# A perceiver block on one core: feed-forward residual added on TensorE, expert shares brought by DMA, and new turn lists for two streams

## The edit

- Block 1: the residual and the bias b2 of the feed-forward part are added in PSUM by two more matmuls per tile (`zT` against the identity, a row of ones against b2), in place of an addition on VectorE and the preparation on GpSimd. The normalisations `nm1` and `nm2` and the copies of the transposed probabilities go from VectorE to ScalarE. The last normalisation is written as two fused operations per tile.
- Change of layout: each group leaves by itself, in smaller transfers, and the last eight are issued by ScalarE.
- First norm of block 2: the root mean square of the normalised row is worked out from its variance, so that no squares are formed, and `R` is written after the input of the transposes.
- Block 2: the 8 `dense` matmuls before `lout` go.
- Block 3: the shares go to DRAM once, and come back by DMA as full 128-row tiles, two pairs per transfer, into two buffers per stream. The fourth matmul of each pair, `c3`, `cmid` and the splitting go; the gate product alternates between two PSUM banks, so that it waits for the Silu of two steps ago.
- Both strings of turns are others.

```diff
-XTURNS = "AABAAABAABAABBAAABAABABAABABBBABBBBBABABABBABB"
+XTURNS = "AABAABABBABAAAAAABABABABAABABBAABBBABBBABABBBB"
...
-TURNS = ("AABAAABABABABBABAAABAABBAABABABABABBABAABAAAAAABAABABABBBBABAABAABABBABAAAABABABABABABABAABAABAA"
-         "BBABBABABABABABABABABABBABBBAABAAABBABBAABABABBABABBAABABABABBBBABAABAAABABAABBAABAABAABABABBABB"
-         "BBBBBAAABBBBABBABAABABBAABABABBBABBBABBABBBBAAABBABBAA")
+TURNS = ("AABAABAABAABBAABABABAABBAABAABABBAABAABBAAAAAAABBABABAABBABABAABABABAABAABABABBBABABABABAABAABAB"
+         "ABBABAAABBAABAABABABABABABABABABABABABAAABBBBBBBBBABAAABBABBABBBBBABABBBAABAAABAABABABBBABBAABBA"
+         "BBBABAABABBBAABABABAAABBBAABAABAABBBABABBBABBAABBBABAB")
...
+        PER = 2
+        NSH = NPAIR // PER
+        cf = [carve(work[g])((GW,), E) for g in range(NG)]
+        shares = nc.dram_tensor("shares", (NG, 2, NPAIR * GW), F32, kind="Internal").ap()
+        share = [[stage[pr * NU + 1][:, b * PER * GW:(b + 1) * PER * GW] for b in range(2)] for pr in range(2)]
...
+        def home(g, a, s2):
+
+            p0 = s2 * T + a * NJ + g * GT
+            return (X[p0:p0 + GT, :].rearrange("j (t d) -> j t d", d=D),
+                    gcols(x_mid, g)[a * S + s2:(a + 1) * S:2, :].rearrange("t (j d) -> j t d", d=D))
...
             for pr in range(2):
-                half = slice(pr * NT * D, (pr + 1) * NT * D)
-                sp.wait_ge(x_done[pr], NU)
-                sp.dma_start(x_mid[:, half], XA[:, half]).then_inc(x_out, 16)
-                sp.wait_ge(x_out, 16 * (pr + 1))
-                for a in range(NA):
-                    for s2 in range(2):
-                        p0 = s2 * T + a * NJ + pr * NT
-                        sp.dma_start(X[p0:p0 + NT, :].rearrange("j (t d) -> j t d", d=D),
-                                     x_mid[a * S + s2:(a + 1) * S:2, half].rearrange("t (j d) -> j t d", d=D)).then_inc(x_home, 16)
+                for u in range(NU):
+                    g = pr * NU + u
+                    sp.wait_ge(x_done[pr], u + 1)
+                    sp.dma_start(gcols(x_mid, g), gcols(XA, g)).then_inc(x_out[u], 16)
+                for u in range(NU):
+                    sp.wait_ge(x_out[u], 16 * (pr + 1))
+                    for a in range(NA):
+                        for s2 in range(2 - pr):
+                            sp.dma_start(*home(pr * NU + u, a, s2)).then_inc(x_home, 16)
...
+            def load_shares(pr, k):
+
+                u, q = divmod(k, NSH)
+                for b in range(2):
+                    sp.dma_start(share[pr][k % 2][b * EI:(b + 1) * EI, :],
+                                 shares[pr * NU + u, b:b + 1, q * PER * GW:(q + 1) * PER * GW].partition_broadcast(EI)).then_inc(
+                                     share_in[pr][k % 2], 16)
+
             for kind, l, pr in STEPS:
+                if kind == "ec":
+                    sp.wait_ge(e_cf, (pr + 1) * NU)
+                    for u in range(NU):
+                        g = pr * NU + u
+                        for b in range(2):
+                            sp.dma_start(shares[g, b:b + 1, :].rearrange("o (p t) -> (o p) t", t=GW),
+                                         cf[g][b:E:2, :]).then_inc(e_home, 16)
+                    sp.wait_ge(e_home, 16 * 2 * NU * (pr + 1))
+                    for k in range(2):
+                        load_shares(pr, k)
+                if kind in ("x0", "x1") and l >= 0 and l % PER == PER - 1:
+                    k = int(kind[1]) * NSH + l // PER + 2
+                    if k < NU * NSH:
+                        sp.wait_ge(x_a[pr], nth(kind, l) + 1)
+                        load_shares(pr, k)
...
-                                last = pe.matmul(banks[bank + (2 - 2 * u)][:, jj * D:(jj + 1) * D],
+                                pe.matmul(banks[bank + (2 - 2 * u)][:, jj * D:(jj + 1) * D],
                                                  hT[g][:, c, jj * D:(jj + 1) * D],
-                                                 w2_sb[:, c, :], start=(c == 0), stop=(c == FFC - 1))
+                                                 w2_sb[:, c, :], start=(c == 0), stop=False)
+                            pe.matmul(banks[bank + (2 - 2 * u)][:, jj * D:(jj + 1) * D], zT[g][:, jj * D:(jj + 1) * D],
+                                      ident[:, :], start=False, stop=False)
+                            last = pe.matmul(banks[bank + (2 - 2 * u)][:, jj * D:(jj + 1) * D], ones[:, :],
+                                             rowv[0:1, B2, :], start=False, stop=True)
                         last.then_inc(ff_out[pr], 1)
...
                     elif kind == "lout":
-                        if u == 0:
-                            dense(banks[bank + 2], 8)
                         pe.wait_ge(l_inv, pi + 1)
                         from_lanes(b1, pr, u).then_inc(l_omm[u], 1)
...
-                        x0, x1, x2, x3 = (banks[4 * pr + k] for k in range(4))
...
                             pe.wait_ge(e_cf, (pr + 1) * NU)
-                        else:
-                            pe.wait_ge(x_silu[pr], n)
+                        elif n >= 2:
+                            pe.wait_ge(x_silu[pr], n - 1)
...
-                        pe.matmul(x0, weg_sb[:, w, :], yT[g][:, :], start=True, stop=True).then_inc(x_gate[pr], 1)
+                        pe.matmul(banks[4 * pr + 2 * (n % 2)], weg_sb[:, w, :], yT[g][:, :], start=True, stop=True).then_inc(x_gate[pr], 1)
...
                         if p >= 0:
-                            if p == 0:
-                                pe.wait_ge(e_c3, g + 1)
-                                pe.wait_ge(e_mid, g + 1)
                             pe.wait_ge(x_a[pr], n)
-                            pe.matmul(x2, spread[:, p * P:(p + 1) * P], c3[g], start=True, stop=True).then_inc(x_comb[pr], 1)
                             if p == 0 and u > 0:
                                 pe.wait_ge(e_xo[pr], u)
                             pe.matmul(x3, wed_sb[:, (p - 1) % (NPAIR + 1), :], act_a[pr], start=(p == 0), stop=False,
...
+                if kind[0] == "c" and kind[1] != "r" and 1 <= int(kind[1:]) <= NT:
+                    m = int(kind[1:]) - 1
+                    act.wait_ge(a_tr[pr], 2 * NU + m + 1)
+                    copy(pcT[:, m, :], banks[bank + 2][:, 0:2 * P]).then_inc(at_pT[pr], 1)
+                for u in range(NU):
+                    g = pr * NU + u
+                    if kind in ("nm1", "nm2"):
+                        act.wait_ge(a_rstd[pr], int(kind[2]) * NU + u + 1)
+                        for jj in range(GT):
+                            last = act.activation(yn[g][:, jj, :], r[g][:, jj, :], ACT.Identity, bias=shift[g][:, jj:jj + 1],
+                                                  scale=rstd[g][:, jj:jj + 1])
+                        last.then_inc(a_norm[pr], 1)
...
+            for u in range(NU):
+                act.wait_ge(x_out[u], 32)
+                for a in range(NA):
+                    act.dma_start(*home(NU + u, a, 1)).then_inc(x_home, 16)
...
-                    if kind == "n1":
-                        if l == 0:
-                            act.wait_ge(q_r, i + 1)
-                        else:
-                            act.wait_ge(r2_ready, i - NG + 1)
+                    if kind == "n1" and l > 0:
...
@@ -878,8 +925,6 @@
                     elif kind == "ec":
                         act.wait_ge(e_ctr, g + 1)
                         copy(cf[g], b0[0:E, :]).then_inc(e_cf, 1)
-                        act.wait_ge(e_c3, g + 1)
-                        copy(c3[g][E:2 * E, :], cmid[g]).then_inc(e_mid, 1)
...
-                        act.activation(act_g[pr], banks[4 * pr], ACT.Silu).then_inc(x_silu[pr], 1)
+                        act.activation(act_g[pr], banks[4 * pr + 2 * (n % 2)], ACT.Silu).then_inc(x_silu[pr], 1)
...
-                        if kind == norm_kind:
+                        if kind == norm_kind and k in (0, 3):
                             pool.wait_ge(a_var[pr], k * NU + u + 1)
                             rsqrt(st, g, mv[g][:, :, 1], GT, eps_ln, a_rstd[pr])
-                    if kind in ("nm1", "nm2"):
-                        k = int(kind[2])
-                        pool.wait_ge(a_norm[pr], k * NU + u + 1)
-                        g_, b_ = ((G1, BE1), (G2, BE2))[k - 1]
-                        affine(g, g_, b_, st, a_scaled[pr])
-                        if k == 2:
-                            pool.wait_ge(a_scaled[pr], NU + 2 * u + 1)
-                            pool.tensor_tensor(r[g], y[g], bc(rowv[:, B2:B2 + 1, :], [P, GT, D]),
-                                               ALU.add).then_inc(a_scaled[pr], 1)
-                    if kind == "nm2" and u == NU - 1:
-                        for k in range(NU):
-                            x_g = gcols(XA, pr * NU + k).rearrange("p (j c) -> p j c", j=GT)
-                            pool.tensor_tensor(x_g, x_g, bc(rowv[:, BE3:BE3 + 1, :], [P, GT, D]),
```

(79 more changed lines are left out.)

## What the kernel has to compute

```python
# block 1, y = layernorm(x)
sa = attention(y, y, y, causal=True);   y = layernorm(y + sa, g1, beta1)
ca = attention(y, Z, Z, causal=False);  y = layernorm(y + ca, g2, beta2)
h = relu(y @ w1 + b1);                  y = layernorm(y + (h @ w2 + b2), g3, beta3)
x = x + y
# block 2, on x = layernorm(x), 2 layers; then x = x + rmsnorm(..)
h = rmsnorm(x, norm1_w[l]);  x = x + delta_attn(h, ...)
h = rmsnorm(x, norm2_w[l]);  g, y = split(h @ Wg[l]);  x = x + silu(g) * y @ Wd[l]
# block 3, on h = layernorm(x)
g = silu(einsum('th,eih->tei', h, w_gate));  u = einsum('th,eih->tei', h, w_up)
routed = einsum('tei,ehi->th', g * u * combine[:, :, None], w_down)
shared = silu(h @ sh_gate.T) * (h @ sh_up.T) @ sh_down.T
x = x + routed + shared
```

## Where the time went without the edit

| | |
|---|---|
| median of 3 runs | 801.89 us (801.55 to 803.47) |
| the profiled execution | 800.73 us, its span 799.0 us |
| PE, PEld, DVE, ACT, POOL busy | 646.9, 436.3, 483.0, 247.4, 95.1 us |
| mean granted TensorE clock | 0.847 |
| block 1 | to 127 us; DVE busy 89.8 of the 117 us from 10 us on |
| change of layout and first norm | 127 to 151 us, PE busy 1.7 us |
| block 2 | 151 to about 588 us; PE busy 346.9 us from 151 to 560 us |
| 690 to 720 us, both streams in the experts | PE busy 30.0 of 30 us, clock 1.0 |

### Its profile

How to read it: one execution, slowest core, us unless ns; L and a number is a source line. 1 busy time by engine, 2 the same in 40 slices (tenths; PEclk the granted TensorE clock), 3 DMA queues, 4 the chain that set the end, 5 groups by cost and what they waited for, 6 DMA issues and landing times.

```text
span 799.0 us, 15736 instructions
## 1 busy us (share of the span) xinstructions
PE 646.9 (81%) x6704; PEld 436.3 (55%) x6704; DVE 483.0 (60%) x1164; ACT 247.4 (31%) x543; POOL 95.1 (12%) x127
## 2 busy tenths in 40 slices
PE   2676890468789999787798699986989799999995
PEld 1433470247678877655597677775534344444442
DVE  4788654577778445557738833558567754445442
ACT  1222420475131432553443034214323122222221
POOL 2344530330000011110200001111020000000000
PEclk9777896685559999988759659966999999999998
DMA  9975013000000000000000050000000000000001
GB/s 346 310 266 193 2 43 63 0 1 2 2 2 3 3 2 1 2 1 2 1 2 2 2 169 2 1 2 1 0 1 0 0 1 8 7 13 0 1 0 27
DMA packets 13318, 29.64 MB, mean 37 GB/s; under 512 B 2272, under 2 KB 7008, under 8 KB 12992
## 3 DMA queue, kind: packets, MB, share of 16 engines
q1 hardware_dynamic: 13248, 28.64, 11.2%
HBM read 26.54 MB, written 2.10 MB: 36 GB/s over the span
## 4 chain that ended last, share of the span: by engine, by line
PE 63%; DVE 26%; ACT 3%; issue 2%; DMA 2%; POOL 2%; SPq 1%; DVEq 0%; POOLq 0%
PE psum L718 7%; PE psum L727 6%; PE psum L713 6%; PE psum L650 5%; PE psum L559 5%; PE psum L525 3%; PE psum L676 3%; PE psum L679 3%; PE psum L586 3%; PE psum L639 2%; PE psum L632 2%; PE psum L429 2%; PE psum L536 2%; PE psum L510 2%; DVE yr L1225 2%
## 5 line engine op out<-in xcount | busy, mean ns | idle before, releaser
L890 ACT ACTIVATE arena<-psum 128x512 f32<-128x512 f32 x68 | 40.5, 597 | 139.4 <-PE psum L713 124.3
L1307 DVE TENSOR_TENSOR arena<-psum,arena 128x512 f32<-128x512 f32 x64 | 44.2, 691 | 57.9 <-PE psum L718 54.7
L727 PE MATMUL psum<-arena,wed_sb 128*128 128x512 f32 x128 | 67.2, 606 | 0.0
L1311 DVE TENSOR_TENSOR arena<-psum,arena 128x512 f32<-128x512 f32 x64 | 44.3, 692 | 27.6 <-PE psum L727 27.4
L745 ACT ACTIVATE arena<-psum 128x512 f32<-128x512 f32 x56 | 33.3, 600 | 67.2 <-PE psum L525 38.5
L525 PE MATMUL psum<-arena 32*64 32x128 f32 x1024 | 42.3, 329 | 6.1 <-ACT arena L745 3.8
L910 POOL TENSOR_TENSOR rstd<-ve,neg_half 128x4 f32<-128x4 f32 x44 | 46.8, 1063 | 3.5
L909 POOL TENSOR_TENSOR ve<-ss,eps_rms 128x4 f32<-128x4 f32 x20 | 4.5, 223 | 343.1 <-ACT yr L784 249.7
L525 PEld LDWEIGHTS psum<-arena 32*64 32x64 f32 x1024 | 37.1, 166 | 12.1 <-ACT arena L745 5.3
L429 PE MATMUL psum<-ident,yn 128*128 128x128 f32 x72 | 14.9, 363 | 34.7 <-DVE yn L988 29.2
L718 PE MATMUL psum<-yT,weu_sb 128*128 128x512 f32 x68 | 36.4, 618 | 6.9 <-DVE arena L1307 6.7
(11 more groups left out here) (291 smaller groups left out, 1351.5 us busy)
## 6 DMA issues: line engine op xcount, KB each, us to landing
arena<-in_ctx_t SPq DMA_DIRECT2D x16, 514.0 KB, 6.3
arena<-in_ctx_z SPq DMA_DIRECT2D x16, 512.0 KB, 8.1
XA<-in_x SPq DMA_DIRECT2D x1, 1024.0 KB, 5.0
zlast<-in_ctx_last SPq DMA_DIRECT2D x4, 256.0 KB, 15.5
x_mid<-XA SPq DMA_DIRECT2D x2, 512.0 KB, 2.6
X<-x_mid SPq DMA_DIRECT2D x16, 64.0 KB
weg_sb<-in_we_gate SPq DMA_DIRECT2D x2, 512.0 KB, 6.3
weu_sb<-in_we_up SPq DMA_DIRECT2D x2, 512.0 KB, 6.9
```

The costliest lines, as they stand in the source:

```text
L727: pe.matmul(x3, wed_sb[:, (p - 1) % (NPAIR + 1), :], act_a[pr], start=(p == 0), stop=False, skip_group_check=True).then_inc(x_down[pr], 1)
L890: act.activation(act_g[pr], banks[4 * pr], ACT.Silu).then_inc(x_silu[pr], 1)
L1307: dve.tensor_tensor(act_gu[pr], banks[4 * pr + 1], act_g[pr], ALU.mult).then_inc(x_gu[pr], 1)
L1311: dve.tensor_tensor(act_a[pr], banks[4 * pr + 2], act_gu[pr], ALU.mult).then_inc(x_a[pr], 1)
```

## On the chip

Faster: a run takes 6.2% less time than it did.

The kernel after takes 752.1 us (median of 4 runs, 751.79 to 753.47) against 802.49 us before (4 runs): ratio 0.9375, 95% interval 0.9358 to 0.9393. The profiled execution took 751.99 us, its span is 750.2 us.

A forecast was written before the change was run, and what follows sets the result against it. With both streams in the experts it took TensorE's stream of matmuls as the bound, and a chain of small steps from 92 to 151 us. 801.9 - 12 - 10 - 4 = about 776 us, 8 in 10 between 760 and 790 us.

The forecast's parts named there:

- a term of zero: Order of turns in block 2: the prediction had no term for it, 0 with an error of 10 us either way.
- The strongest way to the other side: Block 2 without dense matmuls, turns starving TensorE: granted clock stays low, a tenth of 347 us added, 811 us; slower 0.05.
- The price per level: TensorE in block 2: the same eight matmuls cost twice as much at low clock.
- The experts: Block 3, TensorE-bound: 64 pairs each give back 0.22 us, 14 us, less 2 us for the shares' trip; net -12 us.
- The 2 us charged for the trip of the shares to DRAM: Experts: cost set against the gain for one trip of the shares to DRAM and back per stream, 2 us.
- The dense matmuls: Block 2 chain of waits: four removed pieces counted as 4 us less, as some only filled a wait.
- the two that it read: Dense matmul pieces of 1.73 and 3.53 us that the prediction cited from the chain of waits.
- Ahead of block 2: Path from 92 to 151 us, a chain of small steps over VectorE, GpSimd, DMA and TensorE: net -10 us.
- The first norm without its squares: From 138.55 us to the first transpose at 147.89: the 9.3 us fall by 4 without squares and second GpSimd step.
- Block 1 ended 5.4 us earlier: Block 1: normalisations and copies off VectorE save about 5 us, residual matmuls put 5 on the path, shorter tail returns 3.
- The split transfers of the change of layout: Change of layout: VectorE waits 9.27 us for it; split transfers on two queues save about 3 us.
- The residual on TensorE: Block 1: residual matmuls lengthen a group's 3.73 us by half, 1.9 us each for four groups, 5 us on the path.

## Looking back

### Why the prediction was wrong

It forecast 26 us less and the kernel got 50 us less. The direction and most of the terms held; the step that failed is the one that gave the new turns of blocks 2 and 3 a term of zero, with an error of 10 us either way.

**The turns: forecast 0, measured 16.1 us less.** With every other edit in place and the old turns, the kernel took 768.2 us against 752.1 us. This is the largest single cause that the forecast lacked, and it lies outside the 10 us of error that was allowed. The main cause is TensorE's clock in the second half of block 2 (from stream A's last pivots of layer 1 to its first gate product). There the kernels with the new and the old turns execute the same 2356 matmuls; TensorE is busy 153.8 us at a granted clock of 0.85 with the new ones, and 168.0 us at 0.77 with the old ones, and it rests 28.7 and 28.1 us. So the new order took no rest away in this stretch; it changed which work runs at the lower clock. For example 256 small matmuls of stream B take 13.9 us at a granted clock of 0.50 behind a rest of 3.9 us where the old order is kept, and 7.7 us at 1.00 without one in the new order. The clock of this engine has the two levels 1.2 and 2.4 GHz, and the records of these matmuls come at double distance at the lower one. With the old order put back in 54 of the 246 turns alone, all in this stretch, the time was 768.3 us again (762.5 to 771.6); by trace 11.3 us were lost in the stretch, 8.7 us of them as busy time. In the first half of block 2 the new order does take 6.8 us of rest away, but TensorE is busy 4.2 us longer there, and 2.6 us remain.

The Trainium skill, page "TensorE: Matmul & The Clock Gate", section "What's actually happening", says that the throttled clock is the default and that activity releases it. The trace agrees as far as the two levels go and the rest of 3.9 us ahead of the slow products. It also shows the clock fall without a long rest: from 1.00 to 0.50 in 256 small matmuls that follow a rest of 1.3 us (382.6 us, in the kernel after). What made the clock fall at each single place was not tried and stays open.

**The strongest way to the other side had the sign of the clock wrong.** The forecast saw the clock of block 2 as a danger, since 32 filling matmuls go and the turns could starve TensorE: a tenth of 347 us more, 811 us. The mean clock from the first transposes to stream A's first gate product went from 0.80 to 0.84 instead; with all edits but the turns it was 0.81. The price per level was right; it was only asked what a lower clock would cost, not what a higher one would give.

**The experts: forecast 12 us less, measured 14.1 us.** With the new expert part alone the path behind the first transposes was 14.1 us shorter, which is the 64 removed matmuls at 0.22 us. The 2 us charged for the trip of the shares to DRAM do not show. TensorE's rests among the experts fell from 12.6 to 10.1 us; whether the second gate bank did this was not separated. But the forecast took the parts for independent. The new turns alone leave TensorE at rest for 8.8 us ahead of stream A's first gate product, as VectorE splits the shares behind stream B's last norm; with the shares brought by DMA the rest is 2.2 us. From the first transposes to the end the new turns were worth 4.8 us with the old expert part, and 17.2 us with the new one. By medians the pair gave 32.7 us and the two alone 8.5 and 18.3 us, but the kernel before took anything from 787 to 811 us on that chip, so the size of what only the pair gives is not shown.

**The dense matmuls: forecast 4 us, measured 6.9 us.** With the eight dense matmuls put back in each of the four places, the kernel after took 759.0 us. Their weight there is 9.3 us; more of it lies on the path than was assumed. The forecast took 4 us because some of the four only filled a wait; but three of the four were pieces of the chain that ended last before the change, 7.1 us together, this one beside the two that it read:

```profile
267.77 1.83 PE psum L566 x8
```

With the old turns, the path behind the first transposes took 637.0 us with the expert part alone changed and 626.8 us with all the other edits added. These 10.2 us are 3 us more than the dense matmuls gave with the new turns. With the old turns they weigh more, 11.0 us, since two of the four pieces ran at the lower clock there (3.59 and 3.60 us in place of 1.9 us), and one in the kernel with the new turns. The first norm's later writing of `R` was not run alone, so how the 10.2 us divide stays open.

**Ahead of block 2: forecast 10 us less, measured 9.1 us, by terms that partly miss.** Some of the 9.1 us is scatter: in the profile before, the first transposes started at 147.9 us, and at 145.0 to 146.1 us in three more kernels with the same code up to there, against 138.4 to 140.0 us in four kernels with the new code. The first norm without its squares takes 5.3 us in place of 9.3 us, as forecast (4 us). Block 1 ended 5.4 us earlier, with 3 us forecast; averaged over the same four and four kernels it is 3.5 us, so the sum of this part holds, while its terms do not. The split transfers of the change of layout saved nothing, with 3 us forecast: from the last transfer to DRAM until VectorE went on it was 11.4 us before and is 11.8 us after, as both transfers of the last two groups still start together at the end, and the same two trips follow each other. The residual on TensorE costs 0.84 us per tile (1.73 us from tile to tile, and 3.57 us for a group's four tiles before), 3.4 us per group where 1.9 us was forecast: the two new products of a tile added nearly as much as the 0.89 us that the four products there took before. Why block 1 is shorter all the same, by ScalarE's normalisations, by GpSimd's lighter load or by its turns, was not separated.

In sum, by the profiled spans: 799.0 us before; 782.0 with the new expert part (2.9 us of it ahead of any changed instruction); 766.5 with all but the turns (5.3 us of it ahead of block 2); 750.2 us with the turns.

### What to carry to other kernels

When one order of instructions replaces another, do not give it a term of zero: look up in the trace which long stretches of small matmuls run at the lower clock level, and price both levels, since the same 2356 matmuls here cost 154 or 168 us. Two edits that meet in one engine's queue are to be priced together: with the split of the shares in VectorE's queue the new turns left TensorE 8.8 us at rest, without it 2.2 us. And take a dense filler out once to see whether it still pays: here it cost 6.9 us and left the clock where it was.

### What the hardware showed beside this

A matmul with a contraction over one row was no cheaper here than one over 128 rows: the row of ones against b2 has records of 270 to 373 ns, the full products beside it 273 to 377 ns, and their weight loads take 183 and 192 ns.

The Trainium skill, page "TensorE: Matmul & The Clock Gate", section "LDWEIGHTS (loading the stationary operand)", says that the time of a weight load goes by its columns and not by the contraction. The trace agrees: 183 ns for 1x128 and 192 ns for 128x128.

The 64 loads of the shares landed 3.4 to 5.8 us after their issue, median 4.0 us, and TensorE was busy 153.97 of 154 us from 586 to 740 us: a traffic of 96 GB/s beside it cost it nothing that the trace shows.
